# Bias of the values added on VectorE in PSUM, as bias row times row sum of the attention

## The chip, the cores and the metric

One core of one Trainium2 chip. The metric is device time in microseconds of one launch, median of three runs.

## The reference, cut to what matters

`x` is 64 graphs x 128 nodes x 384 features, `adj` 64 x 128 x 128. Four stages follow one another, each `x = layernorm(x + stage(x))`:

```python
# stage 1, two layers (l)
u = exp(masked(h @ W_left.T, h @ W_right.T scores)) * adj
attention = u / (sum(u) + 1e-10)
ctx = attention @ (h @ W_lin[l].T + b_lin[l])
h = relu(_layer_norm(ctx, ln_a[l], ln_b[l]))
# stages 2 (two layers) and 4 (one layer)
delta = softmax(h @ h.T / sqrt(D)) * adj
attn = delta / (sum(delta) + 1e-10)
hl, hs, hr = h @ wl.T + b_l, h @ ws.T + b_s, h @ wr.T + b_r
ctx = (attn * upper) @ hl + diag(attn) * hs + (attn * lower) @ hr
h = relu(layernorm(ctx) * g + beta)
# stage 3: 12-head attention
```

The products of the attention with a bias, `attn @ (1 b)`, are the row sums of `attn` times the row `b`.

## The kernel before, in words

`build` (L1918) calls `gat_phase` (stage 1), `digcn_phase` (stage 2, L = 2), `mha_phase` (stage 3, not touched) and `digcn_phase` again (stage 4, L = 1). A phase walks over the graphs two at a time. One pass of two graphs through one layer is called a visit here, `v`; an iteration holds 2 L visits (k = 0, 1 are layer 0 of two pairs, k = 2, 3 layer 1), and there are 16 iterations: 64, 64 and 32 visits. Every engine runs its own hand-written program, `half(it, k, ...)`, of calls for one visit; the engines meet by semaphores alone. So the order of the calls in `half` is the order of the work on that engine, and a wait holds everything behind it there.

Names: `tp` is the transposed input of a visit in PSUM, `h_f` its copy in SBUF, `h_hi` and `h_lo` the two parts that the split products use (`split_product`, L134: three matmuls for one, over three slices of 128 features, so nine matmuls for a projection of 384 columns); `pj` is a ring of three PSUM banks for projections, `v_hi` and `v_lo` the two parts of the values, `us` the scores, `cx` the product of attention and values in PSUM, `cn` its normalised or completed form, `stats`, `mv`, `vs`, `rr`, `nm` the steps to its mean and deviation, `tn` the normed rows, `y` the residual sum, `t` between them (`t2`, `t3` in the code).

Stage 1, TensorE, per visit: P0 (the first of three jobs g = W h), the attend of the visit before (`close_visit`, three matmuls for each graph with e_hi and e_lo, into `cx`), P1, P2, P3 (first value job, j = 3), the transposes for the next visit (`open_visit`), scores, P4 (second value job). The value jobs begin with a bias matmul (L668): ones times the two parts of the bias, `b_parts`. VectorE, before a next visit of layer 1: h_hi (cast, L487), um, ua (masks on the scores), h_lo (L491), ea, e_hi, e_lo (L585 to L589); ACT has the relu that makes h_f (L414) and the exp (L458). The last column of cx, made by a column of ones in v_hi, is the row sum `den`.

Stages 2 and 4, TensorE, per visit: scores (L1305), P0 to P3 (upper and lower values of the two graphs), in layer 1 the exps' transposes (L1312) between P2 and P3, the transposes of the next input (L1297) behind P3, P4 and P5 (`self` values), then the attend (L150, g_cx, 12 matmuls of 386 columns). P0 to P3 begin with a bias matmul (L1329). VectorE closes: part, cn = cx + own (L1171), den, dd, stats, vs; then nm, after GpSimd's rr. ACT makes tn, GpSimd multiplies it by the gain row and adds the shift row (L931, L937), VectorE adds the residual (L1203), which its own next close is queued behind. `row_max` (mx, L1143) and the exps of ACT follow the scores.

The bias rows are set up at the head of each phase on VectorE: memsets of b_raw and b_parts, and after all constants have landed (`c_loaded`) two casts and a subtraction (L1280 to L1283); the first projection with a bias waits for them (`dconst` 8).

Of the kernel before, what the change touches and what calls it, by code (L numbers as in the profile page):

```python
# [5 lines left out]
F32 = mybir.dt.float32  # L6
# [6 lines left out]
P = 128  # L13
# [146 lines left out]
def gat_phase(nc, x_in, adj, b_lin, ln_a, ln_b, ln_a_cols, ln_b_cols, shared, weights, next_weights, next_adj, x_out, adj_t_out):  # L160
# [4 lines left out]
    with ExitStack() as ctx:  # L165
# [6 lines left out]
        b_raw = m.sb("b_raw", [L, H])  # L172
        b_rnd = m.sb("b_rnd", [L, H], F32R)
        b_parts = m.sb("b_parts", [L, H], F32R)
        ones = m.sb("ones", [P], F32R)
# [23 lines left out]
        e_lo = m.sb("e_lo", [GB, S], F32R)  # L199
        den = m.sb("den", [GB])  # L200
# [46 lines left out]
        rden_ready = m.sem("rden_ready")  # L247
        cn_ready = m.sem("cn_ready")
# [34 lines left out]
        def _(sp):  # L283
            def constants():
                sp.wait_ge(dconst, 1)
                sp.dma_start(b_raw[0:1], b_lin.unsqueeze(0)).then_inc(c_loaded, 16)
                sp.dma_start(b_raw[32:33], b_lin.unsqueeze(0)).then_inc(c_loaded, 16)
# [51 lines left out]
        def _(pool):  # L339
            pool.wait_ge(c_loaded, 16 * 6)  # L340
# [31 lines left out]
            def half(it, k, has_prev, has_next):  # L372
# [8 lines left out]
                if has_prev and pl == L - 1:  # L381
                    affine(pi, pp, v - 1)
                if has_next:
                    open_visit(ni, nl, np_, v + 1)
                if done:
                    out_norm(it - 1, k)

# [11 lines left out]
        def _(act):  # L399
# [5 lines left out]
            def open_visit(it, l, p, v):  # L405
                act.wait_ge(tp_ready, v + 1)
                if l == 0:
                    act.wait_ge(adjt_stored[p], 16 * it + 16)
                    act.activation(adj_t[p][:], tp[:, :, H:512], ACT.Copy).then_inc(adjt_ready, 1)
                    for b in range(GB):  # L410
                        i = act.activation(h_f[:, :, b, :], tp[:, b, 0:H].rearrange("p (c s) -> p c s", c=KC), ACT.Copy)
# [4 lines left out]
                i.then_inc(f_ready, 1)  # L416
# [8 lines left out]

            def close_visit(v):
# [16 lines left out]
            def half(it, k, has_prev, has_next):  # L443
# [8 lines left out]
                if k < 2:  # L452
                    keep_x(it, k, v)
# [3 lines left out]
                act.wait_ge(ua_ready, v + 1)  # L457
                act.activation(e_s[:], ua[:], ACT.Exp, scale=1.0 / TEMPER).then_inc(e_ready, 1)  # L458
                take_hi(KC + 1, v)
                if has_prev and pl == L - 1:  # L460
                    relu(pi, pp)
                if first(it) and k % 2 == 0 and k // 2 < L - 1:
                    split_weights(k // 2 + 1)

            split_weights(0)
            open_visit(0, 0, 0, 0)
            act.wait_ge(c_loaded, 16 * 6)
# [3 lines left out]
        def _(dve):  # L471
# [3 lines left out]
            dve.memset(b_raw[:], 0.0).then_inc(dconst, 1)  # L475
# [1494 lines left out]
```

## Time and profile before

| | |
|---|---|
| median of 3 runs | 3072.55 us (3071.96 to 3072.75) |
| profiled execution | 3072.53 us, span 3070.8 us, mean granted clock 0.981 |
| PE busy | 2948.5 us, 96% of the span |
| PEld busy | 2865.4 us, 93% |
| DVE busy | 2291.4 us, 75% |
| ACT busy | 1886.8 us, 61% |
| POOL busy | 1451.7 us, 47% |

PE is TensorE's matmuls, PEld its weight loads, DVE VectorE, ACT ScalarE, POOL GpSimd. Busy is the union of the times in which an engine's instructions run. The span is the stretch from the first to the last instruction of the profiled execution; the execution's own time lies 1.7 us above it. The stages are read apart in windows: stage 1 to some 905 us, stage 2 to some 1885, stage 3 to some 2585, stage 4 to the end.

### The profile page before, as it was taken

What the parts mean: (1) busy time and instruction counts of PE and PEld (TensorE: products, weight loads), DVE (VectorE), ACT (ScalarE), POOL (GpSimd) and SP (SyncE); (2) the same over time, 40 slices, a digit from 0 to 9 for tenths busy, and PEclk for the clock granted to TensorE, in tenths of its full rate; (3) what the DMA queues carried; (4) which work ended last, traced back from release to release, by engine and by line L of the source; (5) the groups of instructions that cost most, each with busy time, mean ns of one, the idle gap of its engine ahead of it and who ended that gap; (6) DMA issues with size and microseconds to landing.
All of it is one profiled execution on the core that took longest, in us unless ns stands there. A gap on an engine that the chain in (4) does not pass through costs nothing. (4 is left out here: it accounts for less than half of the span.)

```text
span 3070.8 us, 67287 instructions
## 1 busy us (share of the span) xinstructions
PE 2948.5 (96%) x22144; PEld 2865.4 (93%) x22144; DVE 2291.4 (75%) x5266; ACT 1886.8 (61%) x4947; POOL 1451.7 (47%) x1442
## 2 busy tenths in 40 slices
PE   8999999999978999999999996999999997999997
PEld 8999999999977999999999996998899896999997
DVE  6877777778775766666676675788778775888887
ACT  4444444444435666666666564888888885677676
POOL 1324233233232544544554552556555653677675
PEclk9999999999988999999999998999999997999999
DMA  4010110101111010011011010111111111121211
GB/s 131 28 53 29 41 41 27 53 29 41 39 39 57 25 45 27 24 36 34 26 36 34 26 34 28 62 48 44 40 48 48 41 42 43 57 67 60 72 60 55
DMA packets 123289, 135.85 MB, mean 44 GB/s; under 512 B 8014, under 2 KB 123226, under 8 KB 123228
## 3 DMA queue, kind: packets, MB, share of 16 engines
q1 hardware_dynamic: 123228, 135.07, 14.1%
q8 instruction: 34, 0.56, 0.1%
q14 instruction: 27, 0.22, 0.0%
HBM read 80.51 MB, written 54.53 MB: 44 GB/s over the span
## 5 line engine op out<-in xcount | busy, mean ns | idle before, releaser
L150 PE MATMUL g_pj<-g_w_hi,g_h_hi 128*128 128x384 f32 x2112 | 720.1, 341 | 4.4 <-DVE g_v_lo L1157 4.4
L150 PE MATMUL g_pj<-g_w_hi,g_h_lo 128*128 128x384 f32 x2112 | 712.8, 338 | 0.0
L150 PE MATMUL g_pj<-g_w_lo,g_h_hi 128*128 128x384 f32 x2112 | 484.6, 337 | 0.0
L150 PEld LDWEIGHTS g_pj<-g_w_hi,g_h_hi 128*128 128x128 f32 x2112 | 399.4, 189 | 8.3 <-DVE g_v_lo L1157 8.3
L150 PEld LDWEIGHTS g_pj<-g_w_hi,g_h_lo 128*128 128x128 f32 x2112 | 398.7, 189 | 0.0
L150 PEld LDWEIGHTS g_pj<-g_w_lo,g_h_hi 128*128 128x128 f32 x2112 | 379.1, 188 | 0.0
L1157 DVE TENSOR_TENSOR g_v_lo<-g_pj,g_v_hi 128x384 fp32r<-128x384 f32 x384 | 209.3, 552 | 164.5 <-ACT g_v_hi L1006 164.2
L1590 ACT ACTIVATE mh_e_s<-mh_a_s,mh_nb 128x128 f32<-128x128 f32 x768 | 297.1, 393 | 1.8 <-DVE mh_nb L1680 1.8
L150 PE MATMUL g_pj<-g_h_hi,g_w_hi 128*128 128x256 f32 x1152 | 289.2, 280 | 2.4 <-DVE g_h_hi L487 2.4
L150 PE MATMUL g_pj<-g_h_hi,g_w_lo 128*128 128x256 f32 x1152 | 288.9, 280 | 0.0
L944 POOL TENSOR_TENSOR g_own<-g_vself,g_bself 128x384 f32<-128x384 f32 x192 | 202.5, 1058 | 171.3 <-ACT g_vself L1016 171.2
L1515 POOL TENSOR_TENSOR mh_e_s<-mh_e_s,mh_rd 128x512 f32<-128x512 f32 x192 | 194.6, 1043 | 115.0 <-DVE mh_rd L1697 115.0
L354 POOL TENSOR_TENSOR g_sd<-g_vs,half_c 128x2 f32<-128x2 f32 x64 | 44.6, 696 | 429.5 <-DVE g_vs L518 429.5
L421 ACT ACTIVATE g_g_hi<-g_pj 128x512 fp32r<-128x512 f32 x192 | 114.8, 599 | 213.8 <-PE g_pj L150 213.8
L1006 ACT ACTIVATE g_v_hi<-g_pj 128x384 fp32r<-128x384 f32 x384 | 180.7, 484 | 85.4 <-PE g_pj L150 83.9
L913 POOL TENSOR_TENSOR g_rr<-g_vs,mhalf_c 128x2 f32<-128x2 f32 x96 | 67.4, 702 | 340.7 <-DVE g_vs L1190 340.7
L150 PEld LDWEIGHTS g_pj<-g_h_hi,g_w_hi 128*128 128x128 f32 x1152 | 217.0, 188 | 2.8 <-DVE g_h_hi L487 2.8
L150 PEld LDWEIGHTS g_pj<-g_h_hi,g_w_lo 128*128 128x128 f32 x1152 | 217.3, 189 | 0.0
L150 PE MATMUL g_pj<-g_h_lo,g_w_hi 128*128 128x256 f32 x1152 | 199.6, 281 | 0.0
L1043 ACT ACTIVATE g_tn<-g_cn,g_nm,g_rr 128x384 f32<-128x384 f32 x192 | 125.3, 701 | 98.8 <-DVE g_nm L1195 98.8
L1521 POOL TENSOR_TENSOR mh_a_half<-mh_a_s 128x768 f32<-128x768 f32 x64 | 117.9, 1842 | 125.5 <-DVE mh_a_s L1674 125.5
L496 DVE TENSOR_TENSOR g_g_lo<-g_pj,g_g_hi 128x512 fp32r<-128x512 f32 x192 | 132.7, 691 | 54.8 <-ACT g_g_hi L421 54.8
(198 smaller groups left out, 8380.7 us busy)
## 6 DMA issues: line engine op xcount, KB each, us to landing
x<-o SPq DMA_DIRECT2D x96, 384.0 KB, 2.8
xin<-x SPq DMA_DIRECT2D x96, 384.0 KB, 3.5
xin<-in_x SPq DMA_DIRECT2D x32, 384.0 KB, 3.6
out_x<-o SPq DMA_DIRECT2D x32, 384.0 KB, 2.8
adjin<-in_adj SPq DMA_DIRECT2D x64, 128.0 KB, 3.1
adjin<-adj_t SPq DMA_DIRECT2D x64, 128.0 KB, 3.1
adj_t<-g_adj_t SPq DMA_DIRECT2D x32, 128.0 KB, 2.1
raw<-in_L_gnn_W_left SPq DMA_DIRECT2D x3, 576.0 KB, 4.3
```

Source lines behind the costliest of these rows:

```text
L150: last = pe.matmul(out, a, b, start=(first and i == 0), stop=(close and i == len(products) - 1))
L354: pool.tensor_tensor(sd[:], vs[:], half_c[:], ALU.pow).then_inc(sd_ready, 1)
L421: i = act.activation(g_hi[:, j], pj[:, j % RING, :].rearrange("p (w b s) -> p w b s", w=2, b=GB), ACT.Copy)
L496: i = dve.tensor_tensor(g_lo[:, j].rearrange("p w b s -> p (w b s)"), pj[:, j % RING, :], g_hi[:, j].bitcast(F32).rearrange("p w b s -> p ...
L913: pool.tensor_tensor(rr[:], vs[:], mhalf_c[:], ALU.pow).then_inc(rr_ready, 1)
L944: pool.tensor_tensor(own[:, b], vself[:, b], bself[:, b], ALU.add).then_inc(own_ready, 1)
L1006: act.activation(v_hi[:, j // 2, j % 2, 0:H], pj[:, j % RING, 0:H], ACT.Copy).then_inc(hi_ready, 1)
L1043: i = act.activation(tn[:, b], cn[:, b], ACT.Identity, scale=rr[:, b:b + 1], bias=nm[:, b:b + 1])
L1157: dve.tensor_tensor(v_lo[:, j // 2, j % 2, 0:H], pj[:, j % RING, 0:H], v_hi[:, j // 2, j % 2, 0:H].bitcast(F32), ALU.subtract).then_inc(lo ...
L1515: pool.tensor_tensor(e_s[b][:, heads], e_s[b][:, heads], rd[b][:, heads].unsqueeze(2).broadcast_to([P, HJ, S]), ALU.mult).then_inc(p_ready, 1)
L1521: pool.tensor_tensor(a_half[b][:], a_s[b][:, :, 0:S // 2], a_s[b][:, :, S // 2:S], ALU.add).then_inc(half_ready, 1)
L1590: act.activation(e_s[b][:, h], a_s[b][:, h], ACT.Exp, bias=nb[b][:, h:h + 1], accum_out=esum[b][:, h:h + 1]).then_inc(e_ready, 1)
```

## The change

The bias matmuls, `ones`, `b_parts` and their set-up go. In stage 1, `close_sums` copies the row sum to SBUF (`den_s`) and `add_bias` adds, for each graph, bias row times row sum to cx in place, in PSUM; ACT's cn waits for that. In stages 2 and 4 v_hi and v_lo are two columns wider, with ones that give cx the row sums of the upper and the lower attention; `row_sums` copies them (`rs`) and `add_bias` makes four such additions per visit, before cn = cx + own (`add_own`). Each bias is loaded as a row broadcast to all partitions.

In stage 1 the input's split changes too: for layer 0, ACT writes h_hi straight from PSUM and VectorE takes h_lo from PSUM; for layer 1, ACT makes h_hi from h_f and the cast on VectorE goes. h_lo now stands ahead of um and ua.

The calls within `half` are put in another order on all engines: TensorE in stages 2 and 4 transposes the exps after P0 and attends before P5; VectorE closes with row sums, sums, bias additions, row max, own, stats; GpSimd does the attention first and the next visit's masks behind the shift row; ACT's norm goes behind its attention split.

```diff
@@ stage 1
             def close_visit(v):
                 act.wait_ge(rden_ready, v + 1)
                 for b in range(GB):
+                    act.wait_ge(z_ready, GB * v + b + 1)
                     act.activation(cn[:, b], cx[:, b, 0:H], ACT.Copy, scale=rden[:, b:b + 1]).then_inc(cn_ready, 1)
...
+                    i.then_inc(f_ready, 1)
+                    act.wait_ge(f_ready, 2 * it + p + 1)
+                    i = act.activation(h_hi[p][:], h_f[:], ACT.Copy)
+                i.then_inc(hh_ready, 1)
...
+            def add_bias(l, v):
+                dve.wait_ge(den_ready, 2 * v + 1)
+                for b in range(GB):
+                    dve.scalar_tensor_tensor(cx[:, b, 0:H], bl_rows[:, l], den_s[:, b:b + 1], cx[:, b, 0:H],
+                                             ALU.mult, ALU.add).then_inc(z_ready, 1)
...
-                    pe.matmul(bank[:, 0:H], ones[:], b_parts[:, l], start=True, stop=False)
@@ stages 2 and 4
+            def row_sums(v):
+                dve.wait_ge(cx_ready, v + 1)
+                dve.tensor_copy(rs[:], cx[:, :, H + 1:H + 3]).then_inc(rs_ready, 1)
+
+            def add_bias(l, v):
+                dve.wait_ge(rs_ready, v + 1)
+                for b in range(GB):
+                    dve.scalar_tensor_tensor(cx[:, b, 0:H], b_rows[:, l, 0], rs[:, b, 0:1], cx[:, b, 0:H],
+                                             ALU.mult, ALU.add).then_inc(u_ready, 1)
+                for b in range(GB):
+                    dve.wait_ge(u_ready, GB * v + b + 1)
+                    dve.scalar_tensor_tensor(cx[:, b, 0:H], b_rows[:, l, 1], rs[:, b, 1:2], cx[:, b, 0:H],
+                                             ALU.mult, ALU.add).then_inc(z_ready, 1)
...
-                if s < 2:
-                    pe.matmul(pj[:, j % RING, 0:H], ones[:], b_parts[:, 2 * l + s], start=True, stop=False)
...
                 scores(v)
                 project(0, it, l, p, v)
+                if l:
+                    transpose_exps(it, l, p, v)
                 project(1, it, l, p, v)
                 project(2, it, l, p, v)
-                if l:
-                    transpose_exps(it, l, p, v)
                 project(3, it, l, p, v)
                 if has_next:
                     open_visit(ni, nl, np_, v + 1)
-                for j in range(4, JOBS):
-                    project(j, it, l, p, v)
+                project(4, it, l, p, v)
                 attend(v)
-
+                project(5, it, l, p, v)
...
@@ GpSimd, stages 2 and 4
+                attention(it, k // 2, k % 2, v)
                 if has_prev:
                     deviation(v - 1)
-                if has_next:
-                    open_visit(ni, nl, np_, v + 1)
-                attention(it, k // 2, k % 2, v)
...
                     shift_rows(pi, pp)
+                if has_next:
+                    open_visit(ni, nl, np_, v + 1)
                 add_own(v)
```

VectorE in stage 1, a visit whose successor is of layer 1, from the last value split of the visit before. Before:

```order
L496 TENSOR_TENSOR g_g_lo<-g_pj,g_g_hi 128x512
L499 TENSOR_TENSOR g_v_lo<-g_pj,g_v_hi 128x384
L487 CAST g_h_hi<-g_h_f 128x768
L579 TENSOR_TENSOR g_um<-g_us,g_masks 128x512
L581 TENSOR_TENSOR g_ua<-g_um 128x256
L491 TENSOR_TENSOR g_h_lo<-g_h_f,g_h_hi 128x768
L585 TENSOR_TENSOR g_ea<-g_e_s,g_adj_t 128x256
L587 CAST g_e_hi<-g_ea 128x256
L589 TENSOR_TENSOR g_e_lo<-g_ea,g_e_hi 128x256
```

and now:

```order
L514 TENSOR_TENSOR g_g_lo<-g_pj,g_g_hi 128x512
L517 TENSOR_TENSOR g_v_lo<-g_pj,g_v_hi 128x384
L491 TENSOR_TENSOR g_h_lo<-g_h_f,g_h_hi 128x768
L497 TENSOR_TENSOR g_um<-g_us,g_masks 128x512
L499 TENSOR_TENSOR g_ua<-g_um 128x256
L503 TENSOR_TENSOR g_ea<-g_e_s,g_adj_t 128x256
L507 CAST g_e_hi<-g_ea 128x256
L509 TENSOR_TENSOR g_e_lo<-g_ea,g_e_hi 128x256
```

The cast is gone from this engine, and h_lo has moved from between ua and ea to ahead of um.

VectorE in stage 2, a visit of layer 1, from the close of the visit before. Before:

```order
L1166 SCALAR_TENSOR_TENSOR g_part<-g_esum,g_cx 128x2
L1171 TENSOR_TENSOR g_cn<-g_cx,g_own 128x384 x2
L1173 TENSOR_TENSOR g_den<-g_part,g_dself 128x2
L1175 SCALAR_TENSOR_TENSOR g_dd<-g_den 128x2
L1180 BN_STATS g_stats<-g_cn 128x6 x2
L1186 BN_AGGR g_mv<-g_stats 128x2 x2
L1190 TENSOR_TENSOR g_vs<-g_mv,g_dd 128x2
L1143 TENSOR_REDUCE g_mx<-g_us 128x2
L1145 TENSOR_SCALAR g_nb<-g_mx 128x2
L1195 SCALAR_TENSOR_TENSOR g_nm<-g_mv,g_rr 128x2
```

and now:

```order
L1192 COPY g_rs<-g_cx 128x4
L1176 SCALAR_TENSOR_TENSOR g_part<-g_esum,g_cx 128x2
L1179 TENSOR_TENSOR g_den<-g_part,g_dself 128x2
L1181 SCALAR_TENSOR_TENSOR g_dd<-g_den 128x2
L1197 SCALAR_TENSOR_TENSOR g_cx<-g_b_rows,g_rs,g_cx 128x384 x2
L1201 SCALAR_TENSOR_TENSOR g_cx<-g_b_rows,g_rs,g_cx 128x384 x2
L1153 TENSOR_REDUCE g_mx<-g_us 128x2
L1155 TENSOR_SCALAR g_nb<-g_mx 128x2
L1188 TENSOR_TENSOR g_cn<-g_cx,g_own 128x384 x2
L1207 BN_STATS g_stats<-g_cn 128x6 x2
L1213 BN_AGGR g_mv<-g_stats 128x2 x2
L1217 TENSOR_TENSOR g_vs<-g_mv,g_dd 128x2
```

The four additions into cx stand ahead of the row max, and the row max now ahead of cn and the statistics.

## Rows read from the trace of the kernel before

**Rows 1.** Windows in stages 1, 2, 4: us, busy us (instructions) of PE, PEld, DVE, ACT, POOL; clock.

```profile
40.00:700.00 660.00, 660.00 (x5012) 658.17 (x5013) 517.76 (x1255) 299.84 (x572) 211.94 (x190) 1.00 0.13 41
930.00:1880.00 950.00, 929.66 (x5671) 917.19 (x5672) 626.39 (x1614) 592.24 (x1367) 453.94 (x503) 0.99 0.11 33
2600.00:3050.00 450.00, 450.00 (x2772) 448.90 (x2771) 383.81 (x867) 311.25 (x715) 311.63 (x337) 1.00 0.20 61
```

**Rows 2.** Groups by line, PE: operation, count, busy us, mean ns, idle before.

```profile
L1329 PE MATMUL g_pj<-g_b_parts,g_ones 128*128 128x384 f32 x384 | 143.5, 374 | 25.9 <-DVE g_b_parts L1283 14.5 <-DVE g_v_lo L1157 11.5
```

**Rows 3.** Timeline of PE, stage 2: start us, us, operation.

```profile
1499.87 1.50 PE L1305 MATMUL g_us<-g_h_f 128*128 128x128 f32 x12
1501.13 0.42 PE L1329 MATMUL g_pj<-g_b_parts,g_ones 128*128 128x384 f32 x1
...
1502.95 0.34 PE L1329 MATMUL g_pj<-g_b_parts,g_ones 128*128 128x384 f32 x1
...
1504.70 0.34 PE L1329 MATMUL g_pj<-g_b_parts,g_ones 128*128 128x384 f32 x1
```

**Rows 4.** Groups by line, DVE, 800 to 1700 us.

```profile
L1171 DVE TENSOR_TENSOR g_cn<-g_cx,g_own 128x384 f32<-128x384 f32 x102 | 51.8, 547 | 0.0
```

**Rows 5.** Timeline of DVE, stage 2.

```profile
1500.17 1.02 DVE L1171 TENSOR_TENSOR g_cn<-g_cx,g_own 128x384 f32<-128x384 f32 x2
...
1502.89 0.42 DVE L1143 TENSOR_REDUCE g_mx<-g_us 128x2 f32<-128x256 f32 x1
...
1504.39 0.29 DVE L1151 CUSTOM_DVE_ANT_0 g_junk<-g_e_s,g_masks 128x128 f32<-128x128 f32 x1 [0.44 <-ACT g_e_s L1026]
```

**Rows 6.** Timeline of all engines, stage 1, a visit before one of layer 1.

```profile
443.42 0.56 DVE L487 CAST g_h_hi<-g_h_f 128x768 fp32r<-128x768 f32 x1 [0.31 <-ACT g_h_f L414]
...
445.12 0.95 DVE L491 TENSOR_TENSOR g_h_lo<-g_h_f,g_h_hi 128x768 fp32r<-128x768 f32 x1
...
446.76 0.42 DVE L589 TENSOR_TENSOR g_e_lo<-g_ea,g_e_hi 128x256 fp32r<-128x256 f32 x1
...
447.71 0.34 PE L150 MATMUL g_cx<-g_v_hi,g_e_hi 128*128 128x386 f32 x1
```

**Rows 7.** Groups by line, ACT, 800 to 1700 us.

```profile
L1000 ACT ACTIVATE g_h_hi<-g_h_f 128x768 fp32r<-128x768 f32 x26 | 22.1, 850 | 0.0
```

**Rows 8.** What PE waited for: us, times, longest.

```profile
PE g_pj L1329 <- DVE g_b_parts L1283: 14.5, 2, 9.3
PE g_pj L1329 <- DVE g_v_lo L1157: 11.5, 16, 4.3
...
PE g_pj L150 <- DVE g_v_lo L1157: 4.4, 16, 0.9
```

**Rows 9.** Timeline of all engines, start of stage 4.

```profile
2589.82 2.93 PE L1305 MATMUL g_us<-g_h_f 128*128 128x128 f32 x12 [0.96 <-ACT g_h_f L987]
...
2591.61 3.90 DVE L1128 TENSOR_TENSOR g_w_lo<-raw,g_w_hi 128x1152 fp32r<-128x1152 f32 x3
...
2597.87 0.66 PE L1329 MATMUL g_pj<-g_b_parts,g_ones 128*128 128x384 f32 x1 [5.13 <-DVE g_b_parts L1283]
```

**Rows 10.** Timeline of all engines, stage 4.

```profile
2725.53 1.77 DVE L1203 SCALAR_TENSOR_TENSOR g_y<-g_t,g_xres 128x768 f32<-128x768 f32 x1
...
2729.93 0.16 DVE L1190 TENSOR_TENSOR g_vs<-g_mv,g_dd 128x2 f32<-128x2 f32 x1
...
2733.49 1.85 POOL L931 TENSOR_TENSOR g_t<-g_tn,g_g_row 128x768 f32<-128x768 f32 x1
...
2736.41 1.84 POOL L937 TENSOR_TENSOR g_t<-g_t,g_b_row 128x768 f32<-128x768 f32 x1
...
2739.78 1.77 DVE L1203 SCALAR_TENSOR_TENSOR g_y<-g_t,g_xres 128x768 f32<-128x768 f32 x1
```

**Rows 11.** Windows at the start of stage 4, columns as in the first group.

```profile
2598.00:2602.00 4.00, 4.00 (x13) 4.00 (x14) 0.96 (x5) 0.49 (x1) 1.51 (x3) 0.51 0.02 4
2602.00:2606.00 4.00, 4.00 (x25) 4.00 (x24) 1.32 (x3) 1.25 (x3) 0.00 (x0) 1.00 0.00 0
```

More of the change, by code:

```diff
@@ L171, in gat_phase @@
         w_lo = m.sb("w_lo", [3 * L, KC, H], F32R)
[L172 to L175, printed above, removed]
+        bl_rows = m.sb("bl_rows", [L, H])
         a_cols = m.sb("a_cols", [KC])
@@ L424, in take_hi, with exps @@
                 i.then_inc(hi_ready, 1)
+            def exps(v):
+                act.wait_ge(ua_ready, v + 1)
+                act.activation(e_s[:], ua[:], ACT.Exp, scale=1.0 / TEMPER).then_inc(e_ready, 1)
             def close_visit(v):
@@ L456, in half @@
                     open_visit(ni, nl, np_, v + 1)
-                act.wait_ge(ua_ready, v + 1)
-                act.activation(e_s[:], ua[:], ACT.Exp, scale=1.0 / TEMPER).then_inc(e_ready, 1)
+                exps(v)
                 take_hi(KC + 1, v)
+                if first(it) and k % 2 == 0 and k // 2 < L - 1:
+                    split_weights(k // 2 + 1)
+                if k < 2:
+                    keep_x(it, k, v)
                 if has_prev and pl == L - 1:
                     relu(pi, pp)
-                if first(it) and k % 2 == 0 and k // 2 < L - 1:
-                    split_weights(k // 2 + 1)
             split_weights(0)
             open_visit(0, 0, 0, 0)
-            act.wait_ge(c_loaded, 16 * 6)
+            act.wait_ge(c_loaded, 16 * 5)
             halves(act, L, half, lambda: close_visit(n * NIT - 1))
@@ L697, in half @@
                     close_visit(v - 1)
-                for j in range(1, KC + 1):
-                    project(j, it, l, p, v)
+                project(1, it, l, p, v)
+                project(2, it, l, p, v)
+                project(3, it, l, p, v)
                 if has_next:
@@ L716, in digcn_phase @@
     n = 2 * L
+    HS = H + 4
     TEMPER = float(H) ** 0.5
@@ L1071, in half @@
                     take_transposed(it, k // 2, k % 2)
-                if has_prev:
-                    norm(pi, pl, pp, v - 1)
+                if k // 2 and urgent:
+                    take_transposed(it, k // 2, k % 2)
+                if k != 2:
+                    take_attention(v)
                 if urgent:
@@ L1100, in half @@
                     output(it - 1, k)
-                if first(it) and k % 2 == 0 and k // 2 < L - 1:
-                    split_weights(k // 2 + 1)
+                take_self(1, k % 2, v)
             def last():
@@ L1167, in close_sums @@
                                          ALU.mult, ALU.add).then_inc(part_ready, 1)
-                after(dve, tn_ready, v)
-                for b in range(GB):
-                    dve.wait_ge(own_ready, GB * v + b + 1)
-                    dve.tensor_tensor(cn[:, b], cx[:, b, 0:H], own[:, b], ALU.add).then_inc(cn_ready, 1)
                 dve.wait_ge(part_ready, v + 1)
```

214 lines of the change are left out of this document (110 added, 104 removed).

## The prediction

> **What bounds the kernel now.** I read the busy time by stage first, then the groups of TensorE by line, its waits, and last the timelines of single visits. In stages 1 and 4 TensorE is never idle: 660.00 of 660 us and 450.00 of 450 us at a granted clock of 1.00 [rows 1]. In stage 2 it works 929.66 of 950 us [rows 1]. So in all three stages a matmul that goes is time that goes, until another engine ends last. VectorE works 518, 626 and 384 us in those windows [rows 1], 78%, 66% and 85%; in stage 4 it is the next engine in line. The sum below is made against the profiled execution, 3072.53 us; the median of the three runs is 3072.55, so both can stand for one another. About 0.2%, 6 us, is what a measurement of this kernel can tell from no change.
>
> **TensorE: the bias matmuls go.** 384 are seen in the two digcn stages, 256 and 128, four a visit [rows 2]; by the code there are two a visit in stage 1, 128. Their mean duration is no price, since matmuls overlap: from the bias matmul at 1502.95 to the next at 1504.70 there are ten matmuls of 384 columns, 0.175 us each [rows 3]. 512 x 0.175 = 89 us: 22.3 in stage 1, 44.7 in stage 2, 22.3 in stage 4. The wider attend (388 columns for 386) adds 12 matmuls x 96 visits x 2 columns x 0.00045 us, 1 us.
>
> The Trainium skill, "TensorE: Matmul & The Clock Gate", section on the back-to-back issue gap, gives N/2.4 + 2.5 ns for one warm matmul, 162.5 ns at 384 columns; by it the removal would be an estimated 83 us instead of 89. The timeline's 175 ns decides here.
>
> **VectorE: 512 additions in PSUM come.** No row shows VectorE writing PSUM. The nearest is the addition of cx (PSUM) and own (SBUF), 0.547 us [rows 4]; two in a row take 1.02 us, so each next one adds 0.47 [rows 5]. I take that row: same size, same engine, one operand in PSUM. Bounds: 0.40 (its 384 elements cannot be much quicker than the 0.42 that 256 need in e_lo, [rows 6]) and twice it, 0.94.
>
> **Stage 1: the gain is given back.** The visits that matter are the 32 whose successor is of layer 1. There the cast follows ACT's relu at 443.42 for 0.56, then come um, ua, h_lo (0.95, under which ACT's exp is hidden), ea, e_hi, and e_lo ends at 447.18; TensorE's attend starts at 447.71 [rows 6]. With 0.10 for the hand-over some 0.4 us is spare. With the change ACT writes h_hi, 0.85 us for 128x768 [rows 7], 0.29 more than the cast, and VectorE does h_lo before um, 0.87 us that now delays ua and lies over nothing, while exp (0.42 and its hand-overs) is no longer covered. By hand, with the relu done at 443.4: h_hi ends 444.25, h_lo 445.15, um to ua 446.33, exp 446.83, ea, e_hi, e_lo 448.06, and 0.10 to reach TensorE: 448.16. TensorE, one bias matmul earlier, arrives at 447.54. The wait is 0.6 us. In these visits the norm's chain also begins one copy and two additions later (about 0.7 us net, ACT's cn being partly overlapped), which about uses up what tn has in hand before its transposes; I put 0.1 us on it. 32 x 0.7 = +22 us against -22.3: stage 1 steady 0. Both ends: no wait at all, -22; the h_lo/exp order costing 1.2 us in place of 0.7, +16. In the other 32 visits relu is not there, h_hi and h_lo come from PSUM in four pieces, and the chain starts earlier; I cost them at nothing, the cover being TensorE's P4 and P0 (some 3 us); gone, they would cost up to 0.5 us each. Head and tail: +1.
>
> **Stage 2.** At its start TensorE waits 9.3 us for b_parts, the longest of two such waits that sum to 14.5 [rows 8]; it now waits for the first w_lo slice only. In the start of stage 4, which has the same instructions, the three slices take 3.90 from 2591.61, so the first is done 1.3 us later, about when the scores end (2589.82 + 2.93), and the wait of 5.13 goes nearly whole [rows 9]. I take -9 here and -5 there (bounds -5 and -3, if c_loaded, which VectorE still waits for, holds the first v_lo in the ring of three).
>
> In the loop: -44.7 by the matmuls. The waits for v_lo (11.5 and 4.4 us, 16 times each, the longest 4.3 and 0.9 [rows 8]) should go too, since VectorE takes the first value split earlier and the attention split no longer stands between the later ones in the same place; without the one of 4.3, which I leave where it is, that is 7.2 + 4.4: -12. Against that, layer-1 visits now want the exps transposed after P0. From the end of attend: P5 nine matmuls of 0.175, 1.57; scores 1.26; P0 1.82 less its bias matmul, 1.65 [rows 3]: TensorE is there at 4.48. VectorE's close work is rs, part, den, dd, four additions, about 2.5 us, so row max, which waits for the scores at 2.83 plus hand-over, is not held; from row max to the end of exp the trace has 1.50 us (1502.89 to 1504.39) [rows 5]: 3.07 + 1.50 = 4.57 and a hand-over of 0.1. A wait of 0.2 us, 32 times: +6. Loop -51. Bounds: -65 (no new wait, and all the window's 20 us of idle time gone, [rows 1]), -30 (the four additions hold row max or the residual in one visit of two, 0.8 us each).
>
> **Stage 4: VectorE's loop ends last.** The residual starts every 14.25 us, 2725.53 and 2739.78 [rows 10], TensorE's own period. Without four bias matmuls TensorE needs 13.55. The loop in the changed order, per visit: residual, closing sums, four additions, add_own, stats; before, residual's end (2727.30) to vs done (2730.09) is 2.79, now + rs 0.15 + 4 x 0.47 = 4.8. Then rr on GpSimd, nm, ACT's norm, to the first g_row multiply: 3.40 before (2733.49), of which GpSimd's masks and attention now stand elsewhere; 2.6 by the durations alone, I take 3.0. From that multiply through out_norm to the end of the addition of b_row: 4.76 (2738.25) [rows 10]. Then the residual: 1.77 beside GpSimd's own addition; 0.95 is what h_lo of the same 128x768 takes [rows 6]; I take 1.2. Sum 13.8: TensorE waits 0.25 us a visit, and the gain is 0.45 x 32 = -14. Bounds 13.55 (-22) and 14.8 (+18).
>
> **Tails.** P5 after attend, and four additions after the last attend, lie open at each digcn stage's end: 2 x 1.5 = +3.
>
> **Sum:** 0 + 1 (stage 1) - 9 - 51 (stage 2) - 5 - 14 (stage 4) + 3 + 1 (columns) = -74: **2998 us**. With half the way to the bounds of its largest terms, 2974 to 3024.
>
> **Rivals.**
> *All of TensorE's time is got back.* ACT and VectorE keep up everywhere: -22 in stage 1, -65, -22, starts -14, +5: -118, 2954. For it: 78% and 66% busy are no bound by themselves. Against it: stage 1's 0.4 us of slack.
> *VectorE binds.* Stage 4 stays at 14.25 or goes above, stage 2 gets -30, stage 1 +10: 10 - 30 + 0 - 14 + 4 = -30, 3043. For it: 85% busy in stage 4, plus 2 us of work a visit out of 14.25, would be 14.1 if nothing shrank. Against it: several of its operations are long only by company, such as the residual.
> *Slower: an addition in place in PSUM costs far more than the row I took it from.* Some 320 of the 512 lie on a chain that by my account ends last (64 in stage 1, 128 in stage 2, 128 in stage 4). At x us more each, 320x is lost: from x = 0.23, a step of 0.70 us, the whole change loses. At twice the row, +150 - 74 = +76: 3149. Nothing shows such a price, but nothing shows the operation either.
> *Slower: TensorE's clock.* The new short waits could bring the granted clock down. After the long wait at stage 4's start it was 0.51 for 4 us, the 1.2 GHz level, with 13 matmuls begun against 25 in the next 4 us [rows 11]: 1.9 us lost. 64 new waits at that price are +122, less 74: 3121. Against it: stage 2 has two short waits in each iteration now [rows 8] at a clock of 0.99 [rows 1], its start included. The Trainium skill, same page, "A second HAM failure mode: psum-queue depth-cycling", tells of a kernel whose micro-idles between groups made the clock oscillate; by that rule this rival would come true, and stage 2's rows speak against it.
> That the change doesn't do what it says is nearly excluded, as the order of TensorE's instructions holds no bias matmul any more; it would give 3072.
>
> **How the numbers follow.** Forecast 0.58; all time got back 0.17; VectorE binds 0.17; dear addition 0.05; clock 0.02; no change 0.01. Faster is the sum of the first three, 0.92; within 0.2%: 0.02, the last and the edge between; slower 0.06. The range is the forecast's own 2974 to 3024, widened until it holds about half of each of the two cases beside it: 2955 to 3045, with some 2 in 10 left out.
>
> **What would show it.** Right: the visits of stage 4 at 13.6 to 14.0 us with short waits of TensorE for own or cn's chain; a wait of attend for e_lo of about 0.6 us in half of stage 1's visits, and stage 1 as long as before; the waits for b_parts and for v_lo gone from stage 2; additions in PSUM of 0.55 us. Wrong: additions near 1 us, a granted clock under 0.95 in a steady stretch, stage 1 clearly shorter, or stage 4 still at 14.25.

## The result, and the profile after

The changed kernel takes 2993.97 us, median of 4 runs (2992.9 to 2995.52), against 3072.26 of the kernel before on the same chip: ratio 0.9747, 95% interval 0.9731 to 0.9762. The prediction was 2998, and the range held it. The profiled execution's span is 2992.8 us, 78.0 less than before.

First the page: the span, and the busy time of each engine, which answer to the table of before.

```profile
span 2992.8 us, 67557 instructions
...
PE 2874.5 (96%) x21632; PEld 2775.5 (93%) x21632; DVE 2390.2 (80%) x5894; ACT 1932.6 (65%) x4979; POOL 1455.9 (49%) x1442
```

TensorE has 512 matmuls less and 74 us less of work, VectorE 99 us more. Then the windows of stages 1, 2 and 4, which answer to [rows 1] (us, busy us and instructions of PE, PEld, DVE, ACT, POOL; granted clock):

```profile
40.00:700.00 660.00, 649.35 (x4872) 637.62 (x4870) 518.68 (x1359) 311.91 (x591) 198.12 (x186) 1.00 0.13 41
930.00:1810.00 880.00, 872.86 (x5355) 859.79 (x5354) 704.16 (x1908) 607.64 (x1357) 451.45 (x497) 1.00 0.12 37
2550.00:2960.00 410.00, 410.00 (x2530) 407.33 (x2529) 381.27 (x989) 306.44 (x688) 317.70 (x329) 1.00 0.21 65
```

Stage 1 was full (660.00 of 660.00) and now has 10.65 us of holes in the window. Stage 2 lost holes. Stage 4 is still full, and VectorE works 93% of it. The clock is 1.00 in all three.

Where the 78 us came from is read best from the attends, one per visit. The table gives the start of the first matmul on g_cx of the first and the last visit of each stage; the differences between neighbours add up to the span.

| from, to | before, us | after, us | difference |
|---|---|---|---|
| start to first attend of stage 1 | 30.83 | 30.02 | -0.8 |
| stage 1, first to last attend (63 visits) | 871.73 | 881.18 | +9.5 |
| to first attend of stage 2 | 45.08 | 32.74 | -12.3 |
| stage 2, first to last (63 visits) | 931.57 | 876.36 | -55.2 |
| stage 3 and the start of stage 4 | 731.42 | 727.34 | -4.1 |
| stage 4, first to last (31 visits) | 440.93 | 422.06 | -18.9 |
| to the end | 19.24 | 23.10 | +3.9 |

One iteration of stage 1, one of stage 2 and one visit of stage 4, in the timeline of TensorE (start us, duration, operation):

```profile
422.98 0.34 PE L150 MATMUL g_cx<-g_v_hi,g_e_hi 128*128 128x386 f32 x1
...
437.21 0.42 PE L150 MATMUL g_cx<-g_v_hi,g_e_hi 128*128 128x386 f32 x1 [0.37 <-issue]
...
451.49 0.41 PE L150 MATMUL g_cx<-g_v_hi,g_e_hi 128*128 128x386 f32 x1 [0.38 <-issue]
...
465.19 0.34 PE L150 MATMUL g_cx<-g_v_hi,g_e_hi 128*128 128x386 f32 x1
...
478.82 0.34 PE L150 MATMUL g_cx<-g_v_hi,g_e_hi 128*128 128x386 f32 x1
...
1445.45 0.34 PE L150 MATMUL g_cx<-g_v_hi,g_a_hi 128*128 128x388 f32 x1
...
1459.02 0.34 PE L150 MATMUL g_cx<-g_v_hi,g_a_hi 128*128 128x388 f32 x1
...
1473.23 0.34 PE L150 MATMUL g_cx<-g_v_hi,g_a_hi 128*128 128x388 f32 x1
...
1487.44 0.34 PE L150 MATMUL g_cx<-g_v_hi,g_a_hi 128*128 128x388 f32 x1
...
1501.02 0.34 PE L150 MATMUL g_cx<-g_v_hi,g_a_hi 128*128 128x388 f32 x1
...
2724.40 0.34 PE L150 MATMUL g_cx<-g_v_hi,g_a_hi 128*128 128x388 f32 x1
...
2738.05 0.36 PE L150 MATMUL g_cx<-g_v_hi,g_a_hi 128*128 128x388 f32 x1
```

Stage 1: 14.23, 14.28, 13.70, 13.63, together 55.84 us. Before, the iteration was 55.31 (420.30 to 475.61), visits of 13.72, 13.70, 13.92, 13.98. So the two visits whose successor is of layer 1 became 0.5 to 0.6 us longer, though each has two matmuls less, and the other two became shorter by 0.22 and 0.35 us, where two matmuls fill 0.35. Stage 2: 55.57 for 58.67 (1482.73 to 1541.40). Stage 4: 13.65 for 14.25.

The two waits in those visits of stage 1, in the timeline of all engines:

```profile
433.39 0.96 DVE L491 TENSOR_TENSOR g_h_lo<-g_h_f,g_h_hi 128x768 fp32r<-128x768 f32 x1 [0.66 <-ACT g_h_hi L414]
434.26 0.68 DVE L497 TENSOR_TENSOR g_um<-g_us,g_masks 128x512 f32<-128x512 f32 x1
...
435.89 0.42 DVE L503 TENSOR_TENSOR g_ea<-g_e_s,g_adj_t 128x256 f32<-128x256 f32 x1 [0.49 <-ACT g_e_s L427]
...
436.33 0.51 PE L150 MATMUL g_pj<-g_h_lo,g_w_hi 128*128 128x256 f32 x3
...
436.68 0.43 DVE L509 TENSOR_TENSOR g_e_lo<-g_ea,g_e_hi 128x256 fp32r<-128x256 f32 x1
...
443.38 0.87 DVE L552 TENSOR_SCALAR g_tn<-g_cn,g_mv,g_rr 128x384 f32<-128x384 f32 x2
...
443.65 0.69 PE L150 MATMUL g_pj<-g_w_lo,g_h_hi 128*128 128x384 f32 x3
...
444.40 0.85 PE L651 MATMUL g_tp<-ident,g_tn 128*128 128x128 f32 x6
```

TensorE would be at the attend at 436.68 (the last three matmuls of P0 start 0.12 apart from 436.33); it starts at 437.21, 0.1 after e_lo's end at 437.11. That is the wait forecast, 0.53 us. The view puts it down to "issue"; that e_lo ends it is read from these times, and from the runs below in which it goes when h_lo is moved. The second was forecast smaller: TensorE has issued P3 by 444.17, tn ends at 444.25, and the transposes of tn start at 444.40, 0.2 us late, and take 0.1 longer to get going.

### The profile page after: what moved, and what is told of

Same layout as the page of the kernel before. It is cut to its first block and busy times, and to the rows that moved or that the text cites. A ratio compares the mean times of both kernels' runs of the same rounds, so it can differ in the third digit from the quotient of the medians.

```text
span 2992.8 us, 67557 instructions
## 1 busy us (share of the span) xinstructions
PE 2874.5 (96%) x21632; PEld 2775.5 (93%) x21632; DVE 2390.2 (80%) x5894; ACT 1932.6 (65%) x4979; POOL 1455.9 (49%) x1442
## 5 line engine op out<-in xcount | busy, mean ns | idle before, releaser
L150 PE MATMUL g_pj<-g_w_hi,g_h_hi 128*128 128x384 f32 x2112 | 732.6, 347 | 1.9 <-DVE g_v_lo L1167 0.9
L954 POOL TENSOR_TENSOR g_own<-g_vself,g_bself 128x384 f32<-128x384 f32 x192 | 193.1, 1011 | 232.0 <-ACT g_bself L1021 162.0
L940 POOL TENSOR_TENSOR g_t<-g_tn,g_g_row 128x768 f32<-128x768 f32 x62 | 115.4, 1862 | 106.4 <-ACT g_tn L1054 106.4
L150 PEld LDWEIGHTS g_pj<-g_h_lo,g_w_hi 128*128 128x128 f32 x1152 | 163.2, 188 | 0.0
L1027 ACT ACTIVATE g_vself<-g_pj,g_dself 128x384 f32<-128x384 f32 x192 | 110.8, 577 | 71.4 <-PE g_pj L150 70.2
```

The costliest lines, as they stand in the source:

```text
L150: last = pe.matmul(out, a, b, start=(first and i == 0), stop=(close and i == len(products) - 1))
L940: pool.tensor_tensor(t2[:], tn[:], g_row[:].unsqueeze(1).broadcast_to([P, GB, H]), ALU.mult).then_inc(t2_ready, 1)
L954: pool.tensor_tensor(own[:, b], vself[:, b], bself[:, b], ALU.add).then_inc(own_ready, 1)
L1027: act.activation(vself[:, b], pj[:, (LO_JOBS + b) % RING, 0:H], ACT.Copy, scale=dself[p][:, b:b + 1]).then_inc(self_taken, 1)
```

## The experiments

Theory A: in stages 2 and 4 the gain is TensorE's time, which is got back because the new order of calls lays the additions beside TensorE; in stage 1 the order of VectorE's calls gives it away again. The rivals are that the additions' own time decides, or that the order alone does. Times are medians; "before" runs of the same chips stood between 3071.59 and 3072.46.

### The matmuls without the additions, and the additions without the order

**Order alone.** In stages 2 and 4 the new order, with four matmuls a visit of the old shape and no additions:

```diff
+                if s < 2:
+                    pe.matmul(pj[:, j % RING, 0:H], none[:], w_hi[:, w, 0], start=True, stop=False)
                 split_product(
...
-                    add_bias(pl, v - 1)
```

> The new order of calls in stages 2 and 4, but no additions of the upper and lower bias there; in their place four matmuls a visit of the old shape that add zeros (these two biases are left out of the result). Theory A (the gain in the loops is TensorE's): stage 4 back at 14.25 us a visit, stage 2 some 2.8 us an iteration longer than now: 384 x 0.175 = 67 us more than the changed kernel, less a few for the waits that the missing additions end: 3050 to 3061. Theory D (the order brought the gain, by ending old waits): 3020 or less.

3046.04 us, ratio 0.9912 (0.9896 to 0.9929), 52 us more than the changed kernel, 4 us under theory A's range and 26 over theory D's. Visits of stage 4: 14.25 to 14.27 again. Stage 2, first to last attend: 910.1 us, between 931.6 before and 876.4. So the order alone is worth 21 us in stage 2 and nothing in stage 4; the matmuls against the additions are worth 34 and 19. The old waits for v_lo [rows 8] do not appear any more in this run's list.

**Additions with the old order**, on all engines of stages 2 and 4; on VectorE:

```diff
                 if has_prev:
                     row_sums(v - 1)
                     close_sums(pp, v - 1)
                     add_bias(pl, v - 1)
-                if l:
-                    row_max(it, l, p, v)
-                if has_prev:
                     add_own(v - 1)
                     close_stats(v - 1)
...
-                take_lo(0, v)
...
                 diagonal(it, p, v)
+                take_lo(0, v)
```

> The additions on VectorE in stages 2 and 4, but with the calls of all engines there in the order of the kernel before (the additions put between the sums and cn). Theory A (the matmuls' time is only got back because the calls were reordered so that the additions lie beside TensorE): in stage 4 residual 1.77 + close 2.79 + additions 2.1 + 3.40 + 4.76 = 14.8 us a visit, above the 14.25 of before, and in stage 2 row max and the exps come 2 us later, so layer-1 visits stay near 15: 3040 to 3080 in all. Theory C (the order is of no weight, the matmuls' removal is all): stage 4 at 13.6, 2990 to 3000.

3240.91 us, ratio 1.0545 (1.0527 to 1.0562): 169 us slower than before, 247 slower than the changed kernel, and 161 us over the top of theory A's range. What TensorE waited for (us, times, longest):

```profile
PE g_pj L150 <- DVE g_v_lo L1170: 176.6, 96, 7.1
```

and a visit of stage 4 in the timeline of that run:

```profile
2844.32 0.55 DVE L1170 TENSOR_TENSOR g_v_lo<-g_pj,g_v_hi 128x384 fp32r<-128x384 f32 x1
...
2844.92 0.44 PE L150 MATMUL g_pj<-g_w_hi,g_h_hi 128*128 128x384 f32 x1 [1.78 <-DVE g_v_lo L1170]
```

The first v_lo stands behind the additions, cn, the statistics, the residual's statistics, nm and the diagonal. TensorE's fourth projection needs the bank that v_lo frees, and waits 1.78 us. The expectation counted the chain through the residual and left out the ring. So the change is worth -78 us with the new order of calls, and +169 with the old one in stages 2 and 4.

### Which engine's order

Each of these is the changed kernel with one engine's calls in stages 2 and 4 in the old order.

VectorE (the diff is the one just shown, with the later calls that it moves):

> The changed kernel with VectorE's calls alone in the order of before in stages 2 and 4, the additions between the sums and cn; all other engines in the new order. Theory P (the old order is slow because on VectorE the first v_lo, for which TensorE's ring of three banks waits, stands behind nm and the diagonal): most of the 247 us that the old order of all engines costs comes back, 3120 to 3240, with TensorE waiting for v_lo. Theory Q (it is slow by GpSimd's order): 3000 to 3040 here.

GpSimd:

```diff
-                attention(it, k // 2, k % 2, v)
                 if has_prev:
                     deviation(v - 1)
+                if has_next:
+                    open_visit(ni, nl, np_, v + 1)
+                attention(it, k // 2, k % 2, v)
```

> The changed kernel with GpSimd's calls alone in the order of before in stages 2 and 4 (the deviation and the next visit's masks ahead of the attention). Theory P (VectorE's order decides): small, 2995 to 3040, by the attention's split coming later. Theory Q (GpSimd's order decides, since the attention waits behind a deviation that waits for VectorE's additions, and its multiplications lie beside VectorE's operations from SBUF): 3100 or more.

TensorE:

```diff
                 project(0, it, l, p, v)
-                if l:
-                    transpose_exps(it, l, p, v)
                 project(1, it, l, p, v)
                 project(2, it, l, p, v)
+                if l:
+                    transpose_exps(it, l, p, v)
...
-                project(4, it, l, p, v)
+                for j in range(4, JOBS):
+                    project(j, it, l, p, v)
                 attend(v)
-                project(5, it, l, p, v)
```

> The changed kernel with TensorE's calls alone in the order of before in stages 2 and 4: attend behind P5 and next to the scores, the exps' transposes between P2 and P3. By the runs on VectorE and GpSimd the cost of an old order is a call standing in front of what TensorE's ring of three banks waits for; TensorE's own order puts none there. Theory R (only the order on the engines that feed the ring matters): 2990 to 3020. Theory S (the orders fit only as a set: with P5 no longer between attend and scores, VectorE's additions are not hidden when the scores end, and row max and v_lo come late): 3060 or more.

| one engine in the old order | us | ratio to before (95%) | stage 2, stage 4 between first and last attend |
|---|---|---|---|
| VectorE | 3194.15 | 1.0396 (1.0375 to 1.0417) | 1041.1, 456.9 |
| GpSimd | 3294.23 | 1.0722 (1.0683 to 1.0760) | 1066.4, 538.4 |
| TensorE | 3169.37 | 1.0315 (1.0294 to 1.0335) | 991.9, 480.3 |
| all | 3240.91 | 1.0545 (1.0527 to 1.0562) | 1049.0, 499.0 |

Every one of the three costs 175 to 300 us against the changed kernel, GpSimd's alone more than all together. The time of VectorE's run lies in theory P's range and that of GpSimd's run in theory Q's, but each theory had the other run at 3040 or less: neither engine's order decides alone. Theory R (2990 to 3020 for TensorE's run) fell, and theory S's time came: the orders fit as a set. What TensorE waited for, VectorE's run first, where row max, which the exps need, stands behind cn and the statistics again:

```profile
PE g_us L1341 <- ACT g_e_s L1037: 88.1, 32, 2.9
PE g_pj L150 <- DVE g_v_lo L1167: 66.0, 72, 7.5
```

TensorE's run, where v_lo comes late as theory S has it (no wait for the exps is in its list):

```profile
PE g_pj L150 <- DVE g_v_lo L1167: 111.7, 174, 1.9
```

GpSimd's run:

```profile
PE g_pj L150 <- DVE g_v_lo L1168: 207.2, 115, 4.9
```

and what stands behind it, in the timeline of all engines in stage 4:

```profile
2852.81 0.70 POOL L922 TENSOR_TENSOR g_rr<-g_vs,mhalf_c 128x2 f32<-128x2 f32 x1 [3.20 <-DVE g_vs L1218]
...
2854.74 1.42 POOL L932 TENSOR_TENSOR g_au<-g_e_s,g_masks 128x256 f32<-128x256 f32 x2
...
2856.20 0.63 ACT L1049 ACTIVATE g_a_hi<-g_au 128x512 fp32r<-128x512 f32 x1 [4.85 <-POOL g_au L932]
```

GpSimd waits for vs, which comes after the additions, before it may start the attention. ACT, whose new order splits the attention before the second v_hi, waits 4.85 us for it, and every later v_hi with it; so TensorE's ring stands still. In the old set ACT had its v_hi in front. ACT alone in the old order was not run. A part of these losses is the clock's: in stage 2 the granted clock is 0.94 in GpSimd's run, 0.95 in VectorE's and 0.98 with all engines in the old order, but 1.00 in TensorE's run, as in the changed kernel. How large that part is was not measured.

### The additions taken out

```diff
-                    add_bias(pl, v - 1)
```

in all three stages, with cn no longer waiting for them:

> The changed kernel with none of the 512 additions and no matmuls for them (the biases of the values are left out of the result, but for the self bias). Theory A (TensorE is the bound nearly everywhere, and the additions cost only the wait for the norm in stage 1, 0.25 us in 32 visits, the late row max in stage 2, 0.3 us in 32 visits, and 0.07 us a visit in stage 4): 2974, with the wait for e_lo in stage 1 still there. Theory E (the additions' own time is what keeps the gain from being more; 512 x 0.53 = 271 us of VectorE are in good part on the path): 2940 or less. If the additions lie beside TensorE altogether: 2990 or more.

2975.55 us, ratio 0.9685 (0.9669 to 0.9702), as theory A had it. Stage 1, first to last attend: 871.5 us, 9.7 less than with additions; stage 2: 872.7, 3.7 less; stage 4: 420.1, 2.0 less, 13.57 us each visit. So all 512 additions cost 18 us (2993.97 less 2975.55), more than half of it in stage 1, though VectorE works 244 us less without them (2146.0 for 2390.2): the rest is hidden. Theory A's 20 us were made up otherwise, 8, 10 and 2 us in stages 1, 2 and 4. In stages 2 and 4 this run differs from the one of the order alone by the four matmuls a visit and one memset; these fill 37.5 us of stage 2 (910.1 to 872.7) and 21.2 of stage 4 (441.3 to 420.1). In stage 2 the layer-1 visits stay at 14.02 to 14.21 us: the wait there is not the additions' for the greater part.

### Stage 1

**Stage 1 as before**, the rest as changed (the function `gat_phase` of the kernel before):

> Stage 1 as it was before the change, with its bias matmuls; stages 2 and 4 as changed. If stage 1 lost by the change what the visits' lengths say (55.33 us an iteration before, 55.83 now), this is some 8 us faster than the changed kernel: 2986. If the lengths mislead and stage 1's change pays, 2994 or above.

2986.48 us, ratio 0.9721 (0.9705 to 0.9737): stage 1's part of the change is a loss of 7.5 us.

**h_lo between ua and ea again:**

```diff
-                if has_next:
-                    open_lo(nl, np_, v + 1)
                 mask_scores(it, k, v)
+                if has_next:
+                    open_lo(nl, np_, v + 1)
                 mask_exps(k, v)
```

> The changed kernel with one call moved in stage 1: VectorE's h_lo stands between ua and ea again, where ACT's exp runs beside it. Theory A (stage 1 gives its gain back by h_lo lying ahead of um and ua): e_lo ends about 0.9 us earlier, the wait of 0.5 to 0.6 us before the attend goes from the 32 visits before one of layer 1, and their length falls from 14.22 and 14.28 us to about 13.7; some -18 us, 2976. Theory B (stage 1 gives it back by the additions in PSUM, which hold the norm before the transposes): those visits stay at 14.1 or more, 2990 to 2996.

2987.69 us, ratio 0.9725 (0.9709 to 0.9741), a third of the gain expected. The visits before layer 1 fell as theory A said, to 13.82 and 13.76, and the wait of the attend is gone from the list but for one at the start. But the others, from 13.70 and 13.63, rose to 13.97 and 13.87 (medians): there h_lo comes from PSUM early, and being ahead of um keeps it early. Behind ua it comes late for P0, whose last matmul, which reads it, starts some 0.25 us later. Theory B's 14.1 did not come.

**h_lo by layer, and the first g_lo behind the statistics:**

```diff
+                if has_prev:
+                    close_stats(v - 1)
                 take_lo(0, v)
-                if has_prev:
-                    close_stats(v - 1)
...
-                if has_next:
+                if has_next and nl == 0:
                     open_lo(nl, np_, v + 1)
                 mask_scores(it, k, v)
+                if has_next and nl > 0:
+                    open_lo(nl, np_, v + 1)
```

> Two calls of VectorE moved in stage 1 of the changed kernel: h_lo between ua and ea where the next visit is of layer 1, ahead of um where it is of layer 0 (the run that moved it everywhere won 0.4 to 0.5 us in the one kind of visit and lost 0.25 in the other), and the first g_lo behind the statistics of the visit before, not ahead. Theory A (both waits of stage 1 come from the order of the calls, not from the additions' time): visits of 13.4 to 13.5 us before layer 1, others as now (13.6 to 13.7), 54.2 us an iteration for 55.83: -26, 2968. Theory B (the additions hold the norm whatever the order): the visits before layer 1 at 13.8, 2980 or more.

2983.33 us, ratio 0.9708 (0.9691 to 0.9724). Visits of 13.86, 13.77, 13.72, 13.72: the attend's wait is gone, the transposes' is not. The time and the 13.8 are theory B's; theory A is right on the attend's wait alone.

**The norm ahead of the second g_lo too:**

```diff
                 take_lo(0, v)
-                take_lo(1, v)
                 if has_prev:
                     close_norm(v - 1)
+                take_lo(1, v)
```

> As the run with two calls moved in stage 1, but the norm of the visit before (se, rr, tn) stands ahead of the second g_lo, so that one g_lo and not two lies between vs and se. In that run vs came 0.3 us earlier, and the pair of g_lo, 1.29 us, gave it back: se began 4.46 us after the copy of the row sum, before it 4.44. Theory A: tn comes some 0.5 us earlier, the visits before layer 1 fall from 13.8 to 13.4 or 13.5: 2970 to 2973. Theory B (another wait holds the transposes): 2980 or more.

2995.40 us, ratio 0.9747 (0.9731 to 0.9763): 12 us worse. The transposes no longer wait, and the scores do, for the g_lo that was pushed back:

```profile
PE g_us L150 <- DVE g_g_lo L514: 4.1, 18, 0.9
```

The list counts idle time alone. From the last transpose to the first matmul of the scores it is 0.4 us longer in the visits before layer 1 and 0.17 in the others (means over the stage), 18 us in all, against some 6 that the transposes won. From the copy of the row sum at 426.02 to the end of the last of those g_lo at 432.64 VectorE is idle for 0.34 us in that run, in two waits within the norm's own steps. So theory B's time came, though by a wait of the scores and not by another one of the transposes: between the row sum and the scores VectorE has next to no slack, and a call put forward there only moves the wait.

**h_lo by layer alone** (of the run with h_lo by layer and g_lo behind the statistics, the two hunks with `nl`; close_stats stays where the changed kernel has it):

> One call of stage 1 moved: h_lo between ua and ea before a visit of layer 1, ahead of um before one of layer 0; the first g_lo stays where the change has it. If the waits of the two kinds of visit are each their own, an iteration takes what the parts showed: 13.81 + 13.76 (from the run with h_lo between everywhere) + 13.70 + 13.63 (from the changed kernel) = 54.90 us, 0.93 less than the changed kernel, 15 us: 2979 to 2981. If the other move of the run that placed the first g_lo behind the statistics was part of its gain, this is slower than that run: 2984 or more.

2978.08 us, ratio 0.9697 (0.9684 to 0.9710), 1 us under the range worked out from the parts, 16 us under the changed kernel and the fastest that computes everything. The attends of one iteration:

```profile
415.89 0.34 PE L150 MATMUL g_cx<-g_v_hi,g_e_hi 128*128 128x386 f32 x1
...
429.75 0.34 PE L150 MATMUL g_cx<-g_v_hi,g_e_hi 128*128 128x386 f32 x1
...
443.50 0.34 PE L150 MATMUL g_cx<-g_v_hi,g_e_hi 128*128 128x386 f32 x1
...
457.13 0.34 PE L150 MATMUL g_cx<-g_v_hi,g_e_hi 128*128 128x386 f32 x1
...
470.75 0.34 PE L150 MATMUL g_cx<-g_v_hi,g_e_hi 128*128 128x386 f32 x1
```

13.86, 13.75, 13.63, 13.62: 54.86 us, where 54.90 was worked out. Stage 1 takes 865.1 us between its first and last attend, 6.6 less than before the change and 16.1 less than after it. The run with both calls moved takes 869.6 there, so the other move, g_lo behind the statistics, is a loss of some 4.5 us.

### The wait for the exps in stage 2

The run with the norm ahead of the second g_lo, and in it TensorE's transposes of the exps one projection later:

```diff
-                if l:
-                    transpose_exps(it, l, p, v)
                 project(1, it, l, p, v)
+                if l:
+                    transpose_exps(it, l, p, v)
                 project(2, it, l, p, v)
```

> The run before, and in stage 2 TensorE transposes the exps behind P1 instead of behind P0. With and without additions the layer-1 visits show 14.0 to 14.2 us for a sum of matmuls of 13.7 or so: the chain scores, row max, exp is what P0 is too short to cover. Theory A: this wait goes, 0.3 us in 32 visits, 10 us less than the run before: 2960 to 2964. Theory B (the attention, which follows the transposes, then comes late for its attend, or the first v_hi for the ring): no gain or a loss, 2970 or more.

3017.44 us, ratio 0.9820 (0.9804 to 0.9837): 22 us worse than the run that it stands on. The wait for the exps is gone, but the next ones are longer. The time is theory B's; it had named the attend and v_hi, and the list has tn and v_lo:

```profile
PE g_tp L1326 <- ACT g_tn L1056: 14.6, 16, 0.9
...
PE g_pj L150 <- DVE g_v_lo L1169: 7.7, 28, 0.7
```

These are 22.3 us, against 4.5 for the exps and 1.2 for v_lo in the list of the run that it stands on: 17 of the 22 us lost. Why tn comes late behind the later transposes was not followed further. So the wait of 0.3 us that stays is cheaper than this place for the transposes, in which it does not arise.

## Why the prediction was right, point by point

The sum was -74 and the span lost 78.0. That it is so close is partly luck: stage 1 came out 9.5 us dearer than forecast, and the start of stage 2, its visits and those of stage 4 together 12 us cheaper. Each step against the table of attends:

| step | predicted, us | measured, us |
|---|---|---|
| stage 1, visits | 0 (-22 to +16) | +9.5 |
| start of stage 2 | -9 | -12.3, with P5's move and the first visit's matmuls |
| stage 2, visits | -51 (-65 to -30) | -55.2 |
| start of stage 4 | -5 | -4.1, with P5's move and stage 3 |
| stage 4, visits | -14 (-22 to +18) | -18.9 |
| tails, columns, head | +5 | +3.9 - 0.8 |

**The price of a matmul, 0.175 us** [rows 3], held: with 124 of them between the first and last attend of stage 4 (the run of the order alone) it takes 441.3 us, without them and without additions 420.1: 21.2 us, where the price gives 21.7.

**The starts.** From the scores' first matmul to P0's first, stage 2 took 12.25 us before (922.17 to 934.42); now it is 3.29 (931.58 to 934.87): -9.0, the number taken.

**The addition's price.** The groups of VectorE in the changed kernel, 800 to 1700 us, with the row that the price was taken from:

```profile
L1197 DVE SCALAR_TENSOR_TENSOR g_cx<-g_b_rows,g_rs,g_cx 128x384 f32<-128x384 f32 x110 | 62.6, 613 | 0.0
...
L1188 DVE TENSOR_TENSOR g_cn<-g_cx,g_own 128x384 f32<-128x384 f32 x108 | 55.0, 548 | 0.2 <-POOL g_own L954 0.2
```

0.613 us for 0.547 [rows 4]; two in a row take 1.15 for 1.02 [rows 5], 0.53 each. A little dear, far under the 0.70 from which the change would lose by that rival. VectorE's multiply-add of the same size from PSUM into SBUF, in stage 3 of the kernel before, takes 0.548 (L1674, which also reads two tensors), so the 0.065 more go with the result in PSUM or with the factor read from a column of rs, a constant there; no run parted these.

**Stage 1** is the step that was mis-sized. The wait for e_lo was forecast at 0.6 and is 0.53. The wait for the norm was forecast at 0.1, "about uses up what tn has in hand", and is 0.2 and the slow first matmuls behind it; without additions it goes, and stage 1 is 9.7 us shorter. The other visits did not win their two matmuls whole. With 17.0 us for e_lo (32 x 0.53), 2.6 for the attend's first matmul, which takes 0.42 for 0.34 behind its wait, 9.7 for the norm, 2.1 not won by the other visits, and 22.3 for the matmuls, the stage comes to +9.1, where +9.5 was measured. The cause that the prediction named, h_lo ahead of um, is shown: by layer put back, 16 us are won.

**Stage 2.** The sum is close, its parts less so. The waits for v_lo were put at -12, and the order alone, with all matmuls there, wins 21. The matmuls were put at -44.7 and give -37.5, the additions cost 3.7. The new wait for the exps was put at 0.2 us in 32 visits and is 0.3: with the bias matmuls back (the order alone) these visits take 14.66 and 14.62 us for 14.21, 0.4 more where four matmuls fill 0.70, so P0 without its own is too short by the difference. The rows of one such visit:

```profile
1476.93 1.50 PE L1332 MATMUL g_us<-g_h_f 128*128 128x128 f32 x12
...
1478.55 0.42 DVE L1153 TENSOR_REDUCE g_mx<-g_us 128x2 f32<-128x256 f32 x1
...
1479.32 0.68 PE L150 MATMUL g_pj<-g_w_lo,g_h_hi 128*128 128x384 f32 x3
...
1479.57 0.36 ACT L1037 ACTIVATE g_e_s<-g_us,g_nb 128x128 f32<-128x128 f32 x1
...
1480.15 0.43 PE L1339 MATMUL g_us<-ident,g_e_s 128*128 128x128 f32 x2
```

P0 has issued its last matmul by 1479.84, and the transposes start at 1480.15. The additions end just ahead of row max, so they hold it by some 0.1 us, and the run without additions wins 3.7 us in the stage.

**Stage 4** was put at 13.8 us a visit, VectorE's loop ending last and TensorE waiting 0.25 us. It is 13.57 to 13.68, and TensorE is busy throughout; without additions it is 13.57, where the prediction had 13.55 for TensorE alone. The loop is as forecast and has no slack left: the residual takes 1.1 us, from its end to that of vs 5.19, from there to the multiply by the gain row 2.59, to the end of the addition of the shift row 4.79 (medians of 25 visits), and the next residual starts 0.03 us later, where 1.43 us were free before. The prediction had 1.2, 4.8, 3.0 and 4.76. So VectorE's loop and TensorE are within 0.1 us of each other: the step was right and some 0.15 us too long. The residual, taken at 1.2 us, has a median of 1.10 there (mean 1.12; 30 of 31 between 2562 and 2972 us from 1.04 to 1.14), where it was 1.77 [rows 10]: in the new order GpSimd builds masks beside it, and its own addition starts later.

**The rivals.** All of TensorE's time is not got back (-118 was worked out), VectorE does not bind (-30), and the addition is not dear. The clock: half of stage 1's visits now have two short waits (0.5 and 0.2 us), and its granted clock is 1.00, the 2.4 GHz level, as before. The Trainium skill ("TensorE: Matmul & The Clock Gate", "A second HAM failure mode: psum-queue depth-cycling") tells of a kernel whose clock oscillated by micro-idles between groups of matmuls. Here, with waits of 0.2 to 0.5 us, it did not.

## What to carry to other kernels

When work moves from the engine that binds to another, the order of every engine's calls is part of the change: this one wins 78 us in the new order and loses 169 with the old one in stages 2 and 4, and with a single engine left in the old order it loses 97 to 222. Before the sum is made, ask of each added call which buffer of a small ring is freed behind it on the same engine, since TensorE waited there in each of the four runs with an old order (for v_lo, 66 to 207 us). And a call that covers another (h_lo over the exp) must be checked for each kind of successor: what cost 0.5 us in one kind of visit won 0.25 in the other.

## What was not expected of the hardware

**A small operation of VectorE lasted until GpSimd's end.** ynm is two elements a partition. In stage 4 of the run with the old order it takes 1.82 us, and ends with GpSimd's addition beside it:

```profile
2833.30 1.87 POOL L946 TENSOR_TENSOR g_t<-g_t,g_b_row 128x768 f32<-128x768 f32 x1
2833.36 1.82 DVE L1250 SCALAR_TENSOR_TENSOR g_ynm<-g_ymv,g_yr 128x2 f32<-128x2 f32 x1
```

2835.17 and 2835.18. In the changed kernel the same operation starts later beside the same addition and ends with it too:

```profile
2724.67 1.87 POOL L946 TENSOR_TENSOR g_t<-g_t,g_b_row 128x768 f32<-128x768 f32 x1
...
2725.94 0.62 DVE L1247 SCALAR_TENSOR_TENSOR g_ynm<-g_ymv,g_yr 128x2 f32<-128x2 f32 x1
2726.64 1.07 DVE L1230 SCALAR_TENSOR_TENSOR g_y<-g_t,g_xres 128x768 f32<-128x768 f32 x1
```

2726.54 and 2726.56, and the residual follows. So standing later it costs VectorE 0.62 us and not 1.82. In the kernel before it stood as in the old order, with a mean of 1.76 us in stage 4 (0.65 after). With the residual's 0.67 (1.77 to 1.10) that is 1.8 us of VectorE's time a visit, against the four additions' 2.2 (1.15 for each two in a row): the order pays for most of what the additions take. By the windows VectorE's work in a visit of stage 4 is 12.7 us for 12.1 before; the forecast had the gain of the residual alone. The Trainium skill ("SBUF — State Buffer", "SBUF: two separate sides") says that VectorE, with two inputs in SBUF, and a GpSimd operation that reads SBUF take a shared pair of ports in turn, each for a whole instruction, and that the other waits. The rows of ynm agree.

**In a run with an old order the clock fell behind a wait, and cost time again.** In the run with GpSimd's old order, windows of one visit of stage 4 (columns as in [rows 1]):

```profile
2838.00:2841.00 3.00, 0.94 (x8) 0.70 (x7) 1.47 (x5) 1.83 (x4) 1.14 (x2) 1.00 0.00 0
2841.00:2843.00 2.00, 2.00 (x9) 2.00 (x10) 1.39 (x3) 2.00 (x7) 1.45 (x1) 0.71 0.00 0
2843.00:2845.00 2.00, 2.00 (x8) 2.00 (x8) 1.23 (x3) 2.00 (x5) 2.00 (x3) 0.50 0.00 0
```

TensorE is idle for 2.06 us of the first, and in the third it stands at the 1.2 GHz level and begins 8 matmuls in 2 us. By the timeline of the run eleven matmuls take from 2841.81 to 2845.29 to begin, 3.5 us where 0.175 each gives 1.9: an estimated 1.6 us more, behind a wait of 2.06. Over 1000 to 1900 us of that run the granted clock is 0.94. TensorE's run, with waits of up to 1.9 us for v_lo, has 1.00 in stages 2 and 4. So what the clock rival fears was seen on this chip, in three of the four runs with an old order; in the changed kernel, at 1.00 in all three windows, it did not come.
